# Sequences 1 and 2 of the first turn take their places in the engines' order ahead of the usual distance

## The diff under test

The MOVED table gets entries for stages 0 to 25 of sequence 1 (11 to 76 ticks earlier) and stages 0 to 26 of sequence 2 (10 to 132 ticks earlier). The first stages of both now stand among the start stage's products; from there the lead shrinks to zero. The loads of x for lanes 1 and 2 are issued ahead of the scale and shift weights, and that for lane 3 where lanes 2 and 3 were. In the start stage the sines of the other angles and the silu behind them, their arguments, the rotations, the conditioned rows and their product take later ticks. Sequences 1 and 2 drop the small activation that asks for the Silu table ahead of their first Silu.

```diff
--- before.py
+++ after.py
@@ -43,6 +43,13 @@
 ATTENTION_AT = 1526
 EARLY_MASK_AT = (-812, -770, -690, -622, -544, -502, -436, -396, -356, -316, -302, -276)
 MOVED = {
+    (0, 1): -58, (1, 1): -64, (2, 1): -64, (3, 1): -53, (4, 1): -50, (5, 1): -55, (6, 1): -66, (7, 1): -76, (8,
+    1): -74, (9, 1): -74, (10, 1): -65, (11, 1): -65, (12, 1): -65, (13, 1): -66, (14, 1): -68, (15, 1): -70,
+    (16, 1): -70, (17, 1): -70, (18, 1): -70, (19, 1): -70, (20, 1): -66, (21, 1): -55, (22, 1): -44, (23, 1):
+    -33, (24, 1): -22, (25, 1): -11, (0, 2): -120, (1, 2): -121, (2, 2): -121, (3, 2): -106, (4, 2): -102, (5,
+    2): -108, (6, 2): -113, (7, 2): -118, (8, 2): -118, (9, 2): -132, (10, 2): -90, (11, 2): -90, (12, 2): -90,
+    (13, 2): -88, (14, 2): -86, (15, 2): -84, (16, 2): -84, (17, 2): -84, (18, 2): -84, (19, 2): -82, (20, 2):
+    -76, (21, 2): -65, (22, 2): -54, (23, 2): -43, (24, 2): -32, (25, 2): -21, (26, 2): -10,
     (15, 10): -7, (35, 10): 4, (36, 10): -3, (7, 11): -3, (15, 11): -14, (17, 11): 7, (34, 11): 6, (40, 11): 3,
     (10, 12): -10, (15, 12): -14, (18, 12): 6, (21, 12): -4, (35, 12): 9, (36, 12): 2, (41, 12): 32, (4, 13): 7,
     (7, 13): -3, (15, 13): -7, (22, 13): 7, (31, 13): -7, (32, 13): -34, (34, 13): -16, (35, 13): -19, (36, 13): -19,
@@ -240,18 +247,18 @@
         load(w2[:, :, :], tiled("L0_cond_W2"), w_in["w2"])
         for i, name in enumerate(("L0_cond_gamma", "L0_cond_beta")):
             load(gb[:, i, :, :], a[name].rearrange("(c p) d -> p c d", p=P), gb_in)
+        load_x(sp, a, t, 1, 1)
+        load_x(sp, a, t, 2, 2)
         load(wsc[:, :, :], tiled("L0_cond_Wsc"), w_in["wsc"])
         load(wsh[:, :, :], tiled("L0_cond_Wsh"), w_in["wsh"])
         load(w["W_in"][:, :, :], tiled("W_in"), whole_in["W_in"])
-        load_x(sp, a, t, 1, 1)
         load(ti[:, :], a["itok_B_34_63"].partition_broadcast(P), angles_in)
         load(arg[:, 3 * B:4 * B], a["condB_theta"].partition_broadcast(P), angles_in)
         load(arg[:, 4 * B:5 * B], a["condB_phi"].partition_broadcast(P), angles_in)
         load(t["cond"][:, :], a["itok_B_0_2"].rearrange("(o b) -> o b", o=1), cond_in)
         load(t["rows"][:, :, :], a["rows"].partition_broadcast(P), rows_in)
         load(w["W_out"][:, :, :], tiled("W_out"), whole_in["W_out"])
-        for l in range(2, LANES_A):
-            load_x(sp, a, t, l, l)
+        load_x(sp, a, t, 3, 3)
         for n, _k, _m in first:
             if n not in ("W_in", "W_out"):
                 load(w[n][:, :, :], tiled(n), whole_in[n])
@@ -512,10 +519,10 @@
 
 START_AT = {
     "fill": 0, "low": (195, 210, 225, 240),
-    "sin_noise": 0, "hidden": 20, "sin_rest": 82, "silu_step": 83, "high": (185, 200, 215, 230),
+    "sin_noise": 0, "hidden": 20, "sin_rest": 150, "silu_step": 151, "high": (185, 200, 215, 230),
     "noise_args": 0, "vectors": 9, "query_bias": 10, "gains": 33, "hidden2": 36, "scales": 48, "step_args": 50,
-    "rest_args": 64, "ada_rows": 150, "rotations": 110,
-    "turn_vectors": 5, "turn_gains": 15, "hidden_mm": 13, "hidden2_mm": 21, "scales_mm": 40, "ada_mm": 130,
+    "rest_args": 112, "ada_rows": 190, "rotations": 165,
+    "turn_vectors": 5, "turn_gains": 15, "hidden_mm": 13, "hidden2_mm": 21, "scales_mm": 40, "ada_mm": 172,
 }
 
 
@@ -801,7 +808,7 @@
                 j = 0 if st_ == SILU0 else 1
                 if b == 0 and j == 0:
                     act.wait_ge(start.fills, 2)
-                if j == 0:
+                if j == 0 and b not in (1, 2):
                     silu_table()
                 wait_apart(act, s[f"v{j}"], n)
                 silu(l, b, f"s{j}")
```

## What the kernel has to compute

```python
# layer 0: normalised over a whole sequence; scale and shift are per sequence
h = silu(noise_encoding(t, 128) @ W1) @ W2
scale, shift = h @ Wsc, h @ Wsh
y = silu(scale * layer_norm(x, gamma, beta) + shift) @ W_in
out = silu(scale * layer_norm(y, gamma, beta) + shift) @ W_out
x = out + x
# layer 1: one of three products, by the sequence's condition, then a token norm
x = token_norm(x + (nr(x), tsr(x), sr(x))[condition])
# layer 2: token norm with conditioned gains, attention with bias and mask, feed-forward
# layer 3: a rotation of groups of four features by two angles
```

## The kernel as it stood

| what | before |
|---|---|
| time, median of 3 runs | 865.11 us (864.92 to 865.4) |
| profiled execution: own time, span | 862.52 us, 860.7 us |
| TensorE (PE) busy | 779.9 us, 91% |
| VectorE (DVE) busy | 656.5 us, 76% |
| ScalarE (ACT) busy | 589.4 us, 68% |
| GpSimd (POOL) busy | 619.8 us, 72% |
| mean granted TensorE clock | 0.966 of full |

### One profiled run, no edit

The page is one execution under the profiler, slowest core; times in us unless marked ns, Lnnn a source line. Parts: engine busy times, 40 slices in busy tenths (PEclk is TensorE's granted clock), DMA queues, the critical chain, the costliest instruction groups (busy, mean ns, idle before and its releaser), DMA issues. The chain is left out here.

```text
span 860.7 us, 21642 instructions
## 1 busy us (share of the span) xinstructions
PE 779.9 (91%) x7349; PEld 676.6 (79%) x7349; DVE 656.5 (76%) x2218; ACT 589.4 (68%) x1282; POOL 619.8 (72%) x520
## 2 busy tenths in 40 slices
PE   5779889788888999999999999999985999999996
PEld 5558667677766888878787887888764999999996
DVE  3567998999888999989898997999885455555541
ACT  1156666565637888888888887889883567676661
POOL 0153556667677999999999999999952465556553
PEclk9889999999988999999999999999997999999999
DMA  8520611110214665655555555565500000000000
GB/s 280 173 76 14 204 51 38 38 51 26 64 33 123 205 183 183 198 175 189 173 191 179 182 176 182 162 208 184 177 2 1 13 12 24 24 24 24 24 25 24
DMA packets 90781, 92.85 MB, mean 108 GB/s; under 512 B 7534, under 2 KB 86296, under 8 KB 90552
## 3 DMA queue, kind: packets, MB, share of 16 engines
q1 hardware_dynamic: 88952, 88.41, 32.5%
q10 hardware_dynamic: 1728, 3.15, 1.3%
HBM read 87.32 MB, written 4.23 MB: 106 GB/s over the span
## 5 line engine op out<-in xcount | busy, mean ns | idle before, releaser
L1552 POOL TENSOR_TENSOR b_bias<-b_bias,b_mask_sum 128x1024 f32<-128x1024 f32 (+1 forms) x134 | 305.0, 2309 | 1.3
L1353 ACT ACTIVATE b_prob<-b_prob,b_lowest 128x256 f32<-128x256 f32 x512 | 228.4, 505 | 18.5 <-DVE b_lowest L1450 17.5
L1450 DVE CUSTOM_DVE_ANT_0 b_prob<-ps,b_bias 128x256 f32<-128x256 f32 x512 | 193.8, 420 | 23.0 <-PE ps L1247 14.8
L1262 PE MATMUL ps<-ident,b_prob 128*128 128x128 f32 x1024 | 142.3, 280 | 7.6 <-ACT b_prob L1353 4.4
L1262 PEld LDWEIGHTS ps<-ident,b_prob 128*128 128x128 f32 x1024 | 114.9, 142 | 22.8 <-issue 11.7
L1460 DVE COPY b_pT<-ps 128x512 f32<-128x512 f32 x128 | 87.5, 684 | 1.3 <-PE ps L1262 0.9
L1362 ACT ACTIVATE b_pT<-ps 128x512 f32<-128x512 f32 x128 | 75.6, 591 | 16.5 <-PE ps L1262 16.3
L530 PE MATMUL ps<-c_h_part,w_ff 128*128 128x256 f32 x256 | 73.7, 288 | 0.8 <-DVE c_h_part L1736 0.8
L532 PE MATMUL ps<-c_h_part,w_ff 128*128 128x256 f32 x256 | 73.0, 285 | 0.0
L531 PE MATMUL ps<-c_h_part,w_ff 128*128 128x256 f32 x256 | 72.8, 284 | 0.0
L530 PE MATMUL ps<-w_ff,c_act_part 128*128 128x256 f32 x256 | 72.6, 283 | 0.0
(11 more groups left out here) (197 smaller groups left out, 2101.8 us busy)
## 6 DMA issues: line engine op xcount, KB each, us to landing
b_bias<-in_fside_Bx16xSxS SPq DMA_DIRECT2D x64, 1024.0 KB, 5.4
x_lane<-in_x SPq DMA_DIRECT2D x16, 256.0 KB, 3.2
out<-c_rot SPq DMA_DIRECT2D x16, 256.0 KB, 2.1
a_ada<-ada_scratch ACTq DMA_DIRECT2D x12, 256.0 KB, 3.3
b_ff_raw<-in_ff SPq DMA_DIRECT2D x8, 256.0 KB, 5.2
rows<-in_rows SPq DMA_DIRECT2D x1, 1152.0 KB, 8.7
p_w<-in_L_cond_W SPq DMA_DIRECT2D x1, 1024.0 KB, 6.4
w_sr_w<-in_sr_w SPq DMA_DIRECT2D x2, 512.0 KB, 9.7
```

Source lines behind the costliest of these rows:

```text
L1262: last = pe.transpose(ps[:, T_BANK + x % 2, j * P:(j + 1) * P], prob[:, x % NP_, j * P:(j + 1) * P], t["ident"][:, :])
L1353: act.activation(prob[:, r, j * S:(j + 1) * S], prob[:, r, j * S:(j + 1) * S], ACT.Exp, bias=lowest[:, r, j:j + 1], scale=-1.0).then_inc(e ...
L1450: dve.tensor_tensor_reduce(prob[:, r, j * S:(j + 1) * S], ps[:, S_BANK + e, j * S:(j + 1) * S], bias[y % BURSTS][:, 2 * e + j, :], -1.0, 3 ...
L1552: done = pool.tensor_tensor(part, part, mask_sum[b % LANES][:, c:c + 1, :].to_broadcast([P, n, S]), ALU.add)
```

## On the chip

The edit hardly moved the run time (+0.48%).

The changed kernel takes 868.17 us (median of 20 runs, 863.89 to 872.35), against 864.84 us for the kernel before in the same comparison (median of 20). The ratio on record is 1.0048 with a 95% interval of 1.0035 to 1.0060, about 4.1 us slower. The profiled execution has a span of 866.1 us and a granted clock of 0.964 of full. Busy times hardly move (TensorE 782.2 us, VectorE 657.3, ScalarE 590.0, GpSimd 619.3): the work is the same, and 21,642 instructions run in both.

What follows compares the result with a forecast made beforehand. The fill was taken as bound by chains of few sequences, later work by VectorE and TensorE together. TensorE's 6.9 us gain, less 0.6 us for transposes, gave net about 6.3 us, passed to the end: 858.8 us, range 854.5 to 864.5.

Steps and rivals of the forecast that it cites:

- Step 1: From 28.2 to 90 us, the fill is bound by chains of few sequences in flight; VectorE 75% busy, TensorE 78%.
- Step 2: Same stretch: moved work and filled gaps shorten 61.8 us to 55 on TensorE, 6.9 us gained, net about 6.3.
- Step 3: Start stage's sines, rotations, argument reduction and conditioned rows at later ticks: the prediction had no term for them.
- Step 4: Before the scales: sequence 1's transposes stand ahead of the chain of products, giving 0.6 us back.
- Step 5: In the fill, the 3.95 us wait behind a long product stays.
- The reverse case that it named: Sequence 0's chain delayed by what the gaps give, early transposes hold scale products up 2 us: 867 us; slower 0.08.

## Looking back

### Why the prediction was wrong

**The main cause.** Each engine works through its instructions in one fixed order, and in the fill a delay of sequence 0's own chain is largely passed on to the end. That chain runs from its scales through Silu, W_in product, ScalarE's copy of the product, second normalisation (statistics, their mean over all partitions by TensorE, VectorE's copy of the mean), Silu and W_out product to the first residual sum, and from there through hidden product, Gelu and outer product to the second. The change puts sequence 2's instructions, and pieces of the start stage, ahead of that chain's. Measured: with sequence 1's lead alone (start pieces at their old ticks) the kernel took 0.9951 of the time before, a gain of 4.2 us; with sequence 2's lead added it took 1.0025, so that this lead turns a gain of 4.2 into a loss of 2.2 us; with the start pieces at their new ticks as well, which is the whole change, it took 1.0048. The start pieces alone, on the kernel before, took 1.0026, a loss of 2.2 us. Added up (2.2 for the start pieces, 4.2 won by sequence 1's lead, 6.4 lost by sequence 2's) these give a loss of 4.4 us for the 4.1 measured.

The milestones of sequence 0 in the traces, one profile of each kernel, in us; the three columns behind the scales are steps, each counted from the milestone before it.

| kernel | scales read at | to its first residual sum | from there to its second sum | from there until the last sequence leaves the first layers | ratio of times |
|---|---|---|---|---|---|
| before | 28.2 | 18.8 | 19.0 | 199.5 | 1 |
| changed | 30.5 | 23.1 | 19.8 | 197.8 | 1.0048 |
| start pieces alone | 29.3 | 22.0 | 19.9 | 198.6 | 1.0026 |
| both leads, start pieces back | 26.6 | 22.9 | 19.8 | 197.9 | 1.0025 |
| changed, argument reduction in idle time | 29.8 | 19.0 | 22.3 | 197.7 | 1.0022 |
| changed, sequence 2's first Gelu later | 28.8 | 23.1 | 21.4 | 196.4 | 1.0028 |
| only sequence 1 leads, start pieces back | 28.8 | 19.0 | 19.1 | 196.1 | 0.9951 |
| both lead until the first residual sum is copied, start pieces back | 28.8 | 22.9 | 15.6 | 198.7 | 0.9996 |

Work done early is won in the last step: 1.7 us in the changed kernel, 3.4 with sequence 1's lead alone. With that lead, sequence 1's second residual sum follows sequence 0's by 13.1 us instead of 15.9; with sequence 2's lead added, sequence 2's follows sequence 1's by 13.1 instead of 11.6. It is paid for in the two steps of sequence 0: together 42.9 us in the changed kernel against 37.9 before, a loss of 5.1 (by unrounded times), and 38.1 with sequence 1's lead alone, a loss of 0.2. Adding 1.1 us by which the scales themselves are later, the changed kernel loses 4.5 us in its trace, and 4.1 in its times. All of it is lost before 110 us: afterwards the changed kernel follows the one before at a distance of 5.7 to 6 us in the two profiles.

**Step 1, what bounds the stretch.** The prediction read 75 and 78% busy between 28.2 and 90 us as a stretch "bound by the chains of the few sequences in flight". That was right, and the trace after fits it: with less work there, VectorE was busy 39.32 instead of 46.18 us in the same window, and the end came later, not earlier.

**Step 2, the sum, which is the step that failed.** It then took the gain from busy shares, (48.2 - 1.5)/0.85 = 55 us instead of 61.8 on TensorE, as if any work laid into gaps would close them. That came true only for work that did not hold up the chain. Sequence 1's lead left sequence 0's two steps at 38.1 us, for 37.9 before, and the kernel gained 4.2 us of the 6.3 forecast; sequence 2's lead made them 42.8 and turned the gain into a loss. With both leads and the start pieces back, ScalarE began the copy of sequence 0's W_in product 11.5 us behind the scales, because sequence 2's first Silu was ahead of it in the order and waited 2.08 us for VectorE, which had done the argument reduction of the start stage first; with sequence 1's lead alone it began at 8.3, though TensorE ended the products at 7.9 in both. In the changed kernel itself, where that reduction comes later, the copy is not late (8.3), but sequence 2's later stages are in the way: VectorE waited 2.38 us for its second statistics ahead of sequence 0's first sum, and ScalarE 3.50 us for its second Silu ahead of sequence 0's Gelu, which began at 65.54 us though its product ended at about 60.1. How much of the 4.1 us each of these places costs was not measured.

The Trainium skill ("TensorE: Matmul & The Clock Gate", section "Architectural detail: the array is 16× 32×32, not 1× 128×128") says that ScalarE and VectorE take their queues strictly first in, first out, and that TensorE can pull weight loads ahead. The trace with both leads and the start pieces back agrees for ScalarE: that copy, with its input ready by 34.5 us, began at 38.1, behind the Silu.

**Step 3, a term that was missing.** The prediction gave the start pieces (the sines and rotations, the reduction of their arguments, the conditioned rows), which the change puts later, no price. The reduction had been in a place where it hid behind the first products; at its new tick it held VectorE from 41.9 to 45.1 us, between sequence 0's mean product (done at 41.5) and its copy (45.23). Moved with the step arguments into time in which VectorE was idle, all else as changed, it gave 2.1 us back (866.04 us for 868.17): the first sum came 4.8 us earlier, but the next waits, behind the conditioned rows' product and sequence 1's hidden product, took back over half of that. The product of the conditioned rows, 1.9 us ahead of sequence 0's transposes, was not tried by itself.

**Step 4, the delay of the scale products.** It was put at 0.6 us, for sequence 1's transposes; counted from the transposes of the gain vectors to the reading of the scales it is 1.1 us (17.5 for 16.4). Sequence 1's transposes took 0.86 us of TensorE's time; sequence 2's and a mean product stand ahead too, but fell mostly into a wait of 0.75 us that TensorE had there before. A small error.

**Step 5, the wait behind a long product.** VectorE's wait of 3.95 us for sequence 4's mean was to stay. It did not: it measured 0.32 us, and a like one of 3.80 us came up at sequence 3's mean, behind sequence 2's W_out product, where there was none before. That the two are nearly equal is chance. What the prediction did not see either is that the lead adds another of the kind: sequence 1's hidden product now stands ahead of sequence 0's outer product. With the leads cut off before the hidden products (and the start pieces back) the time fell from 1.0025 to 0.9996 of that before, 2.5 us.

**The reverse case that it named.** "Sequence 0's chain, now behind two others in each engine's order, is delayed by as much as the gaps give", at 867 us, was what happened in the main (868.17), though not in its parts, so that the nearness of the number is in part luck: sequence 1 ahead was a gain, not a delay, the scale products were held up by 1.1 us and not by 2, and the start pieces were not in it. It was given 8 chances in 100; the order in the table of ticks, stage by stage against sequence 0's, would have shown sequence 2's Silu ahead of the copy (tick 85 against 98), the argument reduction ahead of the copy of the mean (112 against 126) and sequence 1's hidden product ahead of the outer one (265 against 280).

**What stays open.** Whether it costs anything that a Gelu of sequence 2, with its table loads, now comes between two Silu groups: 1.0028 (1.0008 to 1.0047) with this undone, against 1.0048. Whether sequence 2's lead could pay if it gave way to sequence 0 at each of these places was not run either, nor the kernel with sequence 1's lead alone and the start pieces at their new ticks.

### What to carry to other kernels

Idle shares of a stretch that is bound by a chain can be won only by work that does not hold up that chain. Before pulling another stream forward, write down for each engine which instruction of the pacing chain it will now precede, and whether its own input is ready by then: one that still waits blocks everything behind it. Try the leads one stream at a time; here the lead of sequence 1 was worth 4.2 us and that of sequence 2 cost 6.4.

### What the runs showed of the hardware

Two things were not expected. In two of the eight profiles the 32 small products of the second hidden layer took 3.79 and 4.05 us instead of 6.85, and the granted clock then fell to half. The windows of the run with both leads and the start pieces back (stretch, its length, busy us of PE, PEld, DVE, ACT, POOL, clock, DMA share, GB/s; PEld is TensorE's loading of weights):

```profile
16.00:19.00 3.00, 3.00 (x27) 3.00 (x27) 1.35 (x6) 0.00 (x0) 0.55 (x1) 0.92 0.90 351
19.00:22.00 3.00, 3.00 (x17) 3.00 (x15) 1.86 (x8) 0.00 (x0) 0.56 (x1) 0.50 1.05 367
```

TensorE was busy without a gap from 16 to 22 us; 27 matmuls fitted into the first 3 us, 17 into the next at a granted clock of 0.50, the level of 1.2 GHz. In the changed kernel the same stretches held 16 matmuls each with 1.00 recorded, so the recorded level alone does not tell the pace there. It is why the scales of that run come at 26.6 us, 14.4 behind the gains' transposes instead of 17.5, and why the steps in the table above are counted from the scales. Both these profiles have a mean granted clock below 0.960 (0.958 and 0.956), the other six 0.964 to 0.968. Of the timed executions of kernels in which a sequence leads, 25 of 75 are at 0.960 or below, and none of 64 of the kernel before and of that with the start pieces alone. That all 25 had the quick products is not shown, nor that the wider scatter of the changed kernel's time (863.89 to 872.35 us, before 861.61 to 866.71) comes from them.

Second, VectorE's multiply-add of two tiles (0.75 us as a rule) takes 1.75 us where GpSimd works beside it, here in the changed kernel:

```profile
60.19 1.26 POOL L292 TENSOR_TENSOR w_Wk<-p_stage,w_Wk 128x512 fp32r<-128x512 f32 x1
60.25 1.75 DVE L923 SCALAR_TENSOR_TENSOR a_v<-a_v,a_st,betaT 128x512 f32<-128x512 f32 x1 [0.45 <-POOL a_st L976]
```

It happens twice in the fill of the kernel before too (1.69 us at 50.98, 1.75 at 54.34) and twice in the changed kernel's, so it is no plain part of the difference between them. With sequence 1's lead alone it does not happen there; what that adds to its gain is not shown.
